# A fused polynomial attention, FFN and quantized FFN kernel on eight cores: rings for the weights, rounding by int16 conversion, GpSimd nearly empty

## The diff under test

The weights no longer lie in one buffer with shifted places. Up weights (11 pairs of two units) and down weights (10 groups of one or two units) each pass through a ring of 4 raw and a ring of 3 split slots; a load waits for the low half of the unit 4 before it, a split for the product 3 before it. The ternary gate and up weights have raw buffers of their own; the raw ternary down weights take gate's, once it is rounded. Rounding is the conversion of a scaled f32 to int16 in one instruction, with a second one that clips to bf16 (VectorE, and ScalarE for four pieces). GpSimd keeps `rstd`, the bf16 identity and the three `bit_total`; the high halves are all ScalarE's, the low halves all VectorE's, in batches. Down products stand between up products in TensorE's list. The q8 tiles are transposed by DMA instead of TensorE. The second tile of x is loaded on ScalarE's queue, ahead of the constants. The relu banks rotate over three pairs instead of two, and the warm-up matmuls at the start take another form. The core of the diff:

```diff
+S_AT = 1
+RAW_F, SPLIT_F = 4, 3
+RAW_D, SPLIT_D = 4, 3
+DG = [(0, 1), (1, 2), (3, 2), (5, 2), (7, 2), (9, 2), (11, 2), (13, 2), (15, 1), (16, 1)]
+HB = [(0, 1), (1, 2), (3, 2), (5, 2), (7, 2), (9, 1)]
+TB = [(0, 1), (1, 2), (3, 2), (5, 2)]
+DOWN_CHUNKS = [(0, 3), (3, 6), (6, 8), (8, 10), (10, 11)]
+ROUND_ACT = [(1, 0), (1, 1), (2, 0), (2, 1)]
+Q8T_PARTS = [(0, 6), (6, 11)]
+OUT_PARTS = [(0, 0, 512), (1, 0, 256), (1, 256, 512)]
...
+LOADS = [
...
+    ('x', 0), ('w', 0), ('d', 0), ('w', 1), ('d', 1), ('w', 2), ('w', 3),
+    ('w', 4), ('bit', 0, 0), ('w', 5), ('bit', 0, 1), ('w', 6), ('bit', 0, 2), ('w', 7), ('bit', 0, 3),
+    ('d', 2), ('bit', 1, 0), ('w', 8), ('bit', 1, 1), ('w', 9), ('bit', 1, 2), ('bit', 1, 3), ('d', 3),
+    ('w', 10), ('bit', 2, 0), ('d', 6), ('d', 4), ('d', 5), ('d', 7), ('bit', 2, 1), ('bit', 2, 4),
+    ('bit', 2, 2), ('d', 8), ('d', 9), ('bit', 2, 3),
 ]
...
+PE_ORDER = [
+    ('xt', 0), ('xt', 1), ('up', 0), ('xqt', 0), ('up', 1), ('up', 2), ('xqt', 1), ('up', 3),
+    ('up', 4), ('down', 0), ('up', 5), ('down', 1), ('up', 6), ('down', 2), ('up', 7), ('down', 3),
+    ('up', 8), ('down', 4), ('up', 9), ('down', 5), ('up', 10), ('down', 6), ('bp', 0), ('bp', 1),
+    ('down', 7), ('bp', 2), ('down', 8), ('bp', 3), ('down', 9), ('bp', 4), ('down', 10), ('bp', 5),
+    ('down', 11), ('down', 12), ('down', 13), ('down', 14), ('down', 15), ('down', 16), ('bd', 0), ('bd', 1),
 ]
...
 POOL_ORDER = [
+    ('rstd', 0), ('idb',), ('rstd', 1), ('bit_total', 0), ('bit_total', 1), ('bit_total', 2),
 ]
...
+        raw_f = region[:, 0:RAW_F * 1024].rearrange("p (s c) -> p s c", s=RAW_F)
+        split_f = region[:, RAW_F * 1024:RING_WORDS].bitcast(F16).rearrange("p (s h c) -> p s h c", s=SPLIT_F, h=2)
...
+        raw_d = sb("w_down_raw", [P, RAW_D, 2 * H], F32)
+        split_d = sb("w_down_split", [P, SPLIT_D, 2, 2 * H], F16)
+        raw_gd = sb("w_bit_raw_gate_down", [P, max(KC * I, NI * H)], F32)
+        raw_u = sb("w_bit_raw_up", [P, KC * I], F32)
+        WB = sb("w_bit", [P, 2, KC * I], BF16)
+        WBD = sb("w_bit_down", [P, NI * H], BF16)
...
+            def load_w(p):
+                j = FP[p]
+                if p >= RAW_F:
+                    sp.wait_ge(w_lo, p - RAW_F + 1)
+                if j == "s":
+                    src = w_s
+                elif j < NF - 1:
+                    src = w_f[:, 1024 * j:1024 * (j + 1)]
                 else:
-                    sp.dma_start(WF[:, first:first + 2, :].bitcast(F32)[:, :, 0:U_COLS[-1]],
-                                 w_f_tail.rearrange("p (u c) -> p u c", u=2)).then_inc(got_wf[j], 16)
+                    src = w_f_tail
+                sp.dma_start(raw_pair(p), src).then_inc(got_w[p], 16)
...
 def load_bit(m, k): ...
+                    if k == 0:
+                        for i in range(KC):
+                            rounded(sp, GATE, i)
...
+            def load_d(g):
+                o, c = DG[g]
+                if g >= RAW_D:
+                    sp.wait_ge(d_lo, g - RAW_D + 1)
...
+                sp.wait_ge(q8_ready, t + 1)
+                for n, (c0, c1) in enumerate(Q8T_PARTS):
+                    sp.dma_start_transpose(q8T[:, t, c0:c1, :], q8[:, t, P * c0:P * c1]).then_inc(q8T_ready[t][n], 16)
...
-            def rounded(m, k):
-                raw, _, rows = BITS[m][k]
-                pool.wait_ge(bit_mean, BIT_MEANS * (m + 1))
-                nc.gpsimd.tensor_scalar(raw, raw, rw[0:rows, m:m + 1], MAGIC, ALU.mult, ALU.add).then_inc(bit_round, 1)
...
+            def high_w(p):
+                act.wait_ge(got_w[p], 16)
+                if p >= SPLIT_F:
+                    act.wait_ge(up_ready, p - SPLIT_F + 1)
+                nc.scalar.mul(split_pair(p, 0), raw_pair(p), WS).then_inc(w_hi, 1)
+
+            def high_d(g):
+                act.wait_ge(got_d[g], 16)
+                if g >= SPLIT_D:
+                    act.wait_ge(down_done, sum(DG[g - SPLIT_D]))
+                nc.scalar.mul(split_group(g, 0), raw_group(g), WS).then_inc(d_hi, 1)
...
+            def rounds(m, k):
+                raw, dst, rows = piece(m, k)
+                act.wait_ge(bit_mean, BIT_MEANS * (m + 1))
+                nc.scalar.activation(dst.bitcast(I16), raw, ACT.Copy, scale=rw[0:rows, m:m + 1]).then_inc(bit_round_act, 1)
...
+            nc.scalar.dma_start(xin[:, 1, :], x.rearrange("(n p) h -> n p h", p=P)[1, :, :]).then_inc(got_x[1], 16)
+            nc.scalar.dma_start(idf[:, :], ident).then_inc(got_ident, 16)
             nc.scalar.dma_start(sc[:, :], scal.partition_broadcast(P)).then_inc(got_scalars, 16)
-            nc.scalar.dma_start(idf[:, :], ident).then_inc(got_ident, 16)
             nc.scalar.dma_start(lp[:, :], local_point).then_inc(got_lp, 16)
             act.wait_ge(const_ready, 1)
...
+            def low_w(p):
+                dve.wait_ge(w_hi, p + 1)
+                nc.vector.scalar_tensor_tensor(split_pair(p, 1), raw_pair(p), WS, split_pair(p, 0), ALU.mult,
+                                               ALU.subtract).then_inc(w_lo, 1)
...
+            def rounds(m, k):
+                raw, dst, rows = piece(m, k)
+                dve.wait_ge(bit_mean, BIT_MEANS * (m + 1))
+                nc.vector.tensor_scalar(dst.bitcast(I16), raw, rw[0:rows, m:m + 1], 1.0, ALU.mult,
+                                        ALU.min).then_inc(bit_round_dve, 1)
+
+            def clip(m, k):
+                _, dst, _ = piece(m, k)
+                rounded(dve, m, k)
+                nc.vector.tensor_scalar(dst, dst.bitcast(I16), 1.0, -1.0, ALU.min, ALU.max).then_inc(bit_clip, 1)
...
+            def t_lo(b):
+                o, c = TB[b]
+                dve.wait_ge(t_hi_ready, b + 1)
+                nc.vector.tensor_tensor(t_s[:, 1, o:o + c, :], t32[:, o:o + c, :], t_s[:, 0, o:o + c, :],
+                                        ALU.subtract).then_inc(t_lo_ready, 1)
...
+            def q8_rounded(t):
+                dve.wait_ge(scale_v, SCALE * (t + 1))
+                nc.vector.tensor_scalar(q8[:, t, 0:I].bitcast(I16), prod[:, t, :], qs[:, t:t + 1], None,
+                                        ALU.mult).then_inc(q8_round, 1)
+
+            def q8_clipped(t):
+                dve.wait_ge(q8_round, t + 1)
+                dve.wait_ge(pad_zero, 2)
+                nc.vector.tensor_scalar(q8[:, t, 0:I], q8[:, t, 0:I].bitcast(I16), 127.0, -128.0, ALU.min,
+                                        ALU.max).then_inc(q8_ready, 1)
...
-            warm_up(12)
-            pe.wait_ge(got_ident, 16)
-            for t in range(TT):
-                x_transposes(t)
-            warm_up(4)
+            for n in (512, 512, 512, 512, 256, 256, 256, 256):
+                nc.tensor.matmul(bank[7][:, 0:n], zeros[:, 0:128].bitcast(F32R), zeros[:, 0:n].bitcast(F32R), start=True, stop=True)
+            warm_up(6)
             for what, *n in PE_ORDER:
```

More of the change, by code:

```diff
@@ L108, in bass_kernel @@
     NM = G + 1
-    NU = 2 + 2 * NF
     ND = NM + NF
-    assert TT == 2 and H == 512 and local_point.shape[0] == P and TOK <= 256 and G == 6
+    assert TT == 2 and H == 512 and local_point.shape[0] == P and TOK <= 256 and G == 6 and NC == 3
+    FP = list(range(NF))
+    FP.insert(S_AT, "s")
+    NP = len(FP)
+    PAIR_OF = {j: p for p, j in enumerate(FP)}
+    P_ROWS = [P if j == "s" else F_TILES[j][1] for j in FP]
+    P_COLS = [2 * KC * n for n in P_ROWS]
+    D_ROWS = [P] * NM + [n for _, n in F_TILES]
+    GROUP_OF = {u: g for g, (o, c) in enumerate(DG) for u in range(o, o + c)}
+    H_BATCH_OF = {j: b for b, (o, c) in enumerate(HB) for j in range(o, o + c)}
+    T_BATCH_OF = {m: b for b, (o, c) in enumerate(TB) for m in range(o, o + c)}
     ctx = ExitStack()
@@ L207, in bass_kernel @@
         got_ident = sem("got_ident")
-        got_ws = [sem(f"got_ws{u}") for u in range(2)]
-        got_wf = [sem(f"got_wf{j}") for j in range(NF)]
+        got_w = [sem(f"got_w{p}") for p in range(NP)]
         got_bit = [[sem(f"got_bit{m}_{k}") for k in range(PIECES[m])] for m in range(3)]
+        got_d = [sem(f"got_d{g}") for g in range(len(DG))]
         stored = sem("stored")
@@ L259, in bass_kernel @@
         q8_round = sem("q8_round")
-        q8_v = sem("q8_v")
-        q8_tp = sem("q8_transposed")
-        q8T_ready = sem("q8T_ready")
+        q8_ready = sem("q8_ready")
+        q8T_ready = [[sem(f"q8T_ready{t}_{n}") for n in range(len(Q8T_PARTS))] for t in range(TT)]
         float_ready = sem("float_ready")
@@ L266, in bass_kernel @@
         out_ready = sem("out_ready")
-        def slot(t, u, part, lo=0, n=512):
-            return t[:, u, 512 * part + lo:512 * part + lo + n]
-        def raw_words(t, u, n=512):
-            return t[:, u + SHIFT, :].bitcast(F32)[:, 0:n]
-        U_COLS = [512, 512] + [KC * F_TILES[j // 2][1] for j in range(2 * NF)]
-        D_ROWS = [P] * NM + [n for _, n in F_TILES]
-        FIRST_OVER_UP = 4
-        D_LOADS = [(0, 1), (1, 2), (3, 2), (5, 2)] + [(o + NM, n) for o, n in spans(NF - 1, 3)] + [(ND - 1, 1)]
```

(140 more changed lines are left out.)

408 lines of the change are left out of this document (122 added, 286 removed).

## The computation

```python
xn = layernorm(x)
# 1: polynomial part and SwiGLU FFN, in float
approx_up = xn @ up_w.T
delta = xn @ gate_w.T - local_point
out = approx_up @ local_approx_output.T
for m in 1..6:                       # term m = delta^m / m! * approx_up, kept where |delta| <= 2.5 if m > 4
    out += term[m] @ fuse_weight[:, :, m - 1].T
out += (silu(xn @ ffn_gate_w.T) * (xn @ ffn_up_w.T)) @ ffn_down_w.T
# 2: quantized FFN
def bitlinear(x, w): m = mean(|w|); return x @ (clip(round(w / (m + eps)), -1, 1) * m).T
xq = int4_quant(xn)                  # round(x * sqrt7 / (mean|x| + eps)), clipped to -8..7
prod = bitlinear(xq, w_up) * relu(bitlinear(xq, w_gate)) ** 2
out2 = bitlinear(int8_quant(prod), w_down)   # scale 127 / max|prod| of each token
return x + out + out2
```

## Where the time went without the edit

| what | before |
|---|---|
| median of 3 runs | 165.36 us |
| the 3 runs | 165.09, 167.51, 165.36 us |
| span of the profiled execution, slowest core (the trace lists a span, no time beside it) | 162.6 us |
| spans of the 8 cores | 156.9 to 162.6 us |
| mean granted TensorE clock, die 0, die 1 (of full speed) | 0.790, 0.720 |
| busy: PE, DVE, ACT, POOL | 93.5, 92.0, 62.4, 62.0 us |
| DMA moved | 19.69 MB |

### One profiled run, no edit

How to read it: one execution, slowest core, us unless ns; L and a number is a source line. 1 busy time by engine, 2 the same in 40 slices (tenths; PEclk the granted TensorE clock), 3 DMA queues, 4 the chain that set the end, 5 groups by cost and what they waited for, 6 DMA issues and landing times.

```text
span 162.6 us, 1500 instructions; the slowest of 8 cores (156.9 to 162.6 us)
## 1 busy us (share of the span) xinstructions
PE 93.5 (58%) x498; PEld 54.0 (33%) x501; DVE 92.0 (57%) x156; ACT 62.4 (38%) x111; POOL 62.0 (38%) x64
## 2 busy tenths in 40 slices
PE   7689979800422766491000496399973688123693
PEld 2148868600211555370000142135431243010442
DVE  0579799400307999710020999527750718999712
ACT  3476698940111371431000666038790100713300
POOL 0142448000109999410002999402231029990000
PEclk9978999975555799969655579659999569965569
DMA  4899999998000000099600000087940000000003
GB/s 78 230 352 322 333 345 325 283 329 295 35 0 4 0 2 0 3 311 269 255 0 0 0 4 0 0 229 232 314 160 0 0 0 0 0 4 0 0 0 129
DMA packets 7511, 19.69 MB, mean 121 GB/s; under 512 B 912, under 2 KB 1552, under 8 KB 7504
## 3 DMA queue, kind: packets, MB, share of 16 engines
q1 hardware_dynamic: 7072, 19.53, 37.7%
q10 hardware_dynamic: 432, 0.07, 0.3%
HBM read 19.08 MB, written 0.52 MB: 121 GB/s over the span
## 4 chain that ended last, share of the span: by engine, by line
issue 38%; DVE 25%; POOL 14%; PE 9%; DMA 7%; ACT 4%; SPq 1%; POOLq 0%; DVEq 0%; ACTq 0%
DVE w_up_split L601 7%; DVE w_down_split L607 5%; DMA w_up_split<-in_w_s 5%; POOL w_down_split L429 4%; PE bank L829 4%; POOL w_down_split L407 3%; DVE w_bit L636 3%; POOL h_split L418 3%; DMA w_down_split<-in_w_poly 3%; PE bank L768 2%; DVE w_bit L634 2%; PE bank L754 2%; POOL w_bit_down_raw L429 2%; DVE term L658 1%; ACT w_up_split L470 1%
## 5 line engine op out<-in xcount | busy, mean ns | idle before, releaser
L754 PE MATMUL bank<-xT_split,w_up_split 128*128 128x256 f16 (+1 forms) x240 | 32.4, 298 | 24.3 <-DVE w_up_split L601 21.9
L754 PEld LDWEIGHTS bank<-xT_split,w_up_split 128*128 128x128 f16 (+1 forms) x240 | 25.8, 111 | 30.3 <-DVE w_up_split L601 12.5
L607 DVE SCALAR_TENSOR_TENSOR w_down_split<-w_down_split 128x512 f16<-128x512 f32 (+1 forms) x17 | 23.5, 1426 | 10.0 <-POOL w_down_split L407 9.9
L793 PE MATMUL bank<-w_down_split,h_split 128*128 128x512 f16 (+1 forms) x60 | 17.8, 451 | 11.5 <-DVE w_down_split L607 11.5
L601 DVE SCALAR_TENSOR_TENSOR w_up_split<-w_up_split 128x512 f16<-128x512 f32 (+1 forms) x22 | 18.8, 885 | 7.3 <-POOL w_up_split L399 6.8
L793 PE MATMUL bank<-w_down_split,term_split 128*128 128x512 f16 x42 | 11.5, 434 | 18.2 <-DVE w_down_split L607 18.1
L429 POOL TENSOR_SCALAR w_down_split<-w_down_split,r_w_mean 128x1376 f32<-128x1376 f32 x8 | 16.5, 2076 | 0.0
L407 POOL TENSOR_SCALAR w_down_split<-w_down_split 128x512 f16<-128x512 f32 (+1 forms) x10 | 6.9, 701 | 23.9 <-DMA w_down_split<-in_w_down 12.5
L619 DVE TENSOR_REDUCE w_abs_whole<-w_abs_total 128x1 f32<-128x4 f32 (+1 forms) x3 | 0.5, 157 | 25.9 <-POOL w_abs_total L424 25.9
L809 PE MATMUL bank<-w_bit,xqT 128*128 128x512 bf16 (+1 forms) x46 | 12.2, 422 | 4.8 <-DVE w_bit L636 3.9
L470 ACT ACTIVATE w_up_split<-w_up_split 128x512 f16<-128x512 f32 x13 | 7.9, 626 | 17.4 <-DVE w_up_split L601 13.8
(11 more groups left out here) (86 smaller groups left out, 139.0 us busy)
## 6 DMA issues: line engine op xcount, KB each, us to landing
w_up_split<-in_w_f SPq DMA_DIRECT2D x9, 512.0 KB, 16.4
w_down_split<-in_w_bg SPq DMA_DIRECT2D x4, 688.0 KB, 13.9
w_down_split<-in_w_bu SPq DMA_DIRECT2D x4, 688.0 KB, 21.1
w_down_split<-in_w_down SPq DMA_DIRECT2D x3, 768.0 KB, 11.8
w_down_split<-in_w_poly SPq DMA_DIRECT2D x3, 512.0 KB, 7.5
w_bit_down_raw<-in_w_bd SPq DMA_DIRECT2D x2, 768.0 KB, 10.6
w_bit_down_raw<-in_w_bd SPq DMA_DIRECT2D x2, 512.0 KB, 9.1
xin<-in_x SPq DMA_DIRECT2D x2, 256.0 KB, 5.0
```

The costliest lines, as they stand in the source:

```text
L607: nc.vector.scalar_tensor_tensor(slot(WD, u, 1)[0:rows, :], raw_words(WD, u)[0:rows, :], WS, slot(WD, u, 0)[0:rows, :], ALU.mult, ALU.subt ...
L754: ins = nc.tensor.matmul(to, slot(WF, u, wp, n * k, n), xT[:, xp, k, :], start=(k == 0 and wp == xp), stop=(k == KC - 1 and wp == 1))
L793: ins = nc.tensor.matmul(acc[t][:, :], a, slot(WD, u, wp)[0:rows, :], start=(u == 0 and ap == wp), stop=(u == ND - 1 and ap == 1))
```

## A guess before measuring

TensorE was to bound the body: 90.8 us of work, 3.6 us at the start, 8 us at the end and 12 us of stalls gave a 114 us span; with 3 us more, 117 us, range 106 to 130.

## Timing with the edit

Run time went down by 40.2%.

| what | before | after |
|---|---|---|
| median | 166.11 us (4 runs) | 99.16 us (4 runs, 98.89 to 103.13) |
| ratio, 95% interval | | 0.598 [0.594, 0.602] |
| profiled execution: time, span of the slowest core | span 162.6 us | 99.02 us, span 97.2 us |
| busy PE, DVE, ACT, POOL | 93.5, 92.0, 62.4, 62.0 us | 78.2, 71.0, 61.9, 4.0 us |
| PE idle in the span | 69.1 us | 19.0 us |

The account below looks back on a forecast made before the run.

Parts of the forecast that it names:

- The stopped transfers: Weight transfers of the kernel before stop from 45 to 67 and 122 to 142 us, raw weights awaiting another matrix's memory.
- Rounding in one conversion: In the body, rounding becomes one conversion instead of two passes; no separate size was given.
- GpSimd out of VectorE's way: GpSimd no longer works beside VectorE in the body; down weights' low halves save about 13 us, VectorE ends near 75 us.
- TensorE bounds the body, with 12 us of stalls: After the change TensorE limits the body; an estimated 12 us of stalls, since each ring still holds the queue at times.
- TensorE's work, 90.8 us: TensorE's 93.53 busy us of the kernel before, less twice 1.35 us of q8 transposes that go to the DMA.
- The start, 3.6 us without TensorE work in the first 20: An estimated 3.6 us without TensorE work within the kernel's first 20 us, added to the sum.
- The end, 8 us: Chain from the last product to the transposed q8, ending in a DMA round trip, partly under down products: 8 us.
- The way to the other side: 13 loads waiting for ring slots each expose a 4.28 us landing: 56 us on 107, 163 us; no over-2% gain.
- between span and time: 3 us added to the 114 us span to get the kernel's time.

## Review

### Why the prediction was wrong

The forecast was 117 us, 106 to 130; the time is 99.16 us. The direction was right, the size was not. Two things failed. In the sum, the term for TensorE's work, 90.8 us taken over from the kernel before, measured 78.2 us, and the 12 us of stalls measured 2.9 us. And the account of the kernel before lacked the main cause of its idle time. That cause is no term of the sum, which was built up from the kernel after, so it does not explain why the number was off; it explains where most of the 67 us came from.

**The main cause.** The prediction put the idle time of before down to weights waiting for the memory of another matrix, and to rounding on GpSimd with a slow VectorE beside it. Most of what came off was GpSimd changing six times between elementwise work and the partition all-reduce. It stood idle 50.6 us in these changes, and 40.4 us of them lay on the chain that ended last. With the three all-reduces done by TensorE instead, the kernel before took 125.3 us instead of 166.7: 41 of the 67 us. With one 128x1 subtraction ahead of each all-reduce the kernel after took 127.0 us instead of 99.2. The chain showed "issue 38%" and the list of waits "POOL w_abs_total <- issue: 28.5", and neither was followed up.

**The stopped transfers.** The prediction named two stops, 45 to 67 us and 122 to 142 us, and gave one cause for both. For the first it is right: the first down load was issued at 66.42 us, when the last gate piece was clipped. But that came late because two of the changes stood ahead of it. For the second it is wrong: SyncE issued the last weight load at 108.6 us, and after 122 us none was left to bring. The other stop that a clipped matrix ended, up to the load at 103.7 us, had been passed over:

```profile
80.00:100.00 20.00, 8.30 (x30) 3.36 (x30) 11.58 (x16) 7.75 (x11) 11.99 (x9) 0.61 0.01 1
```

With the waits of the loads kept, but the all-reduces on TensorE and rounding by int16, the kernel before took 108.3 us. With these waits put back into the kernel after, it took 115.7 us, 16.6 us more, part of which is the order of its lists; so what they cost by themselves stays open.

**Rounding in one conversion.** Right as a mechanism, and a real but smaller share: alone it took the kernel before to 153.2 us (13.5 us off), and on top of the removed all-reduces 15.8 us came off (57.2 us less than before for both, 41.4 us for the first alone).

**GpSimd out of VectorE's way.** Right: VectorE's low halves of the down weights took 23.5 us before and 10.6 us after, 12.9 us less where about 13 was forecast, and VectorE ended at 71.0 us busy, where about 75 was forecast. But the 1426 ns that the prediction took for a 128x512 piece is a mean that one instruction makes: the median is 693 ns, and the last piece took 7.35 us, on all eight cores, while GpSimd rounded the down weights:

```profile
137.74 4.40 POOL L429 TENSOR_SCALAR w_bit_down_raw<-w_bit_down_raw,r_w_mean 128x1536 f32<-128x1536 f32 x4
137.79 7.35 DVE L607 SCALAR_TENSOR_TENSOR w_down_split<-w_down_split 96x512 f16<-96x512 f32 x1 [0.51 <-POOL w_down_split L407]
```

With the rounding passes gone from GpSimd and the all-reduces kept, no low half of the down weights took over 1.17 us. The Trainium skill (GPSIMD Engine Reference, section Key points) says that GpSimd shares its SBUF interfaces with VectorE and gets in the way of VectorE instructions with two SBUF inputs, which the low half is; the 7.35 us agree with that.

**TensorE bounds the body, with 12 us of stalls.** Right as to the bound; the stalls were put too high. TensorE is idle 2.9 us from 20 to 88 us.

**TensorE's work, 90.8 us.** This is the term that was mis-sized most: it measured 78.2 us, 12.6 less. The down products had 17.8 + 11.5 us before and take 24.4 us, the ternary products 12.2 and now 9.7, with the same shapes; 1.8 us are the other form of the warm-up matmuls (6.9 and 5.1 us). The granted clock moved: 0.78 of full speed on average on the profiled core before, 0.895 after. One stretch of before, and twelve up products ahead of it and in it:

```profile
41.40:49.00 7.60, 2.74 (x12) 1.65 (x12) 1.49 (x7) 1.31 (x3) 0.00 (x0) 0.50 0.02 8
30.63 1.47 PE L754 MATMUL bank<-xT_split,w_up_split 128*128 128x256 f16 x12 [0.22 <-DVE w_up_split L601]
43.01 2.74 PE L754 MATMUL bank<-xT_split,w_up_split 128*128 128x256 f16 x12 [10.91 <-DVE w_up_split L601]
```

After 10.91 idle us the clock stood at 0.50, its 1.2 GHz level, and twelve products took 2.74 us that had taken 1.47; after, from 60 to 88 us with TensorE busy almost throughout, it is 0.99 to 1.00, the 2.4 GHz level. The busy time of before thus held time bought by its own gaps, and the sum took it over unchanged. The gaps are not all of it. In the kernel before with the all-reduces on TensorE, four cores had a mean clock of 0.88 to 0.93 and 82.3 to 85.9 us of TensorE work, but the other four stayed at 0.77 to 0.79 and 93.6 to 95.9 us; what held these down is not shown.

**The start, 3.6 us without TensorE work in the first 20.** It was 11.3 us. The kernel after ends on an all-reduce, so each execution begins with a change back, and the first `rstd`, which the normalized x and so all of TensorE's products wait for, comes at 14.10 us though its input was there at 7.03. With one elementwise instruction at the end of GpSimd's list the first `rstd` came at 6.73 us, TensorE was idle 6.7 us in the first 20, and the kernel took 96.75 us. So 4.6 of the 7.7 us by which this term was too low come from the same kind of change as the main cause; behind it stood a wait for the scalars.

**The end, 8 us.** This was meant as time without TensorE work between the last product and the transposed q8. That chain went from 80.77 to 91.06 us, 10.3 us, but most of it ran under down products: TensorE waited 2.2 us for the transposes. The sum had no term for what follows TensorE's last instruction, 2.6 us. Together they are the 4.8 us of idle TensorE from 88 us on.

**The way to the other side.** Thirteen loads that each expose their landing: it did not happen. ScalarE waited for ring loads of the up weights 5.5 us in all, 4.3 of them for the first at the start. The prediction's sum for this case was also off: 117 us less 12 us of stalls is 105 us, not 107, and with 56 us gives 161 us, which would be a gain of 2.6%.

The sum, then: TensorE's work 12.6 us less, stalls 9.1 us less, the start 7.7 us more, 4.8 us of idle TensorE at the end instead of 8, and 2.0 instead of 3 us between span and time; 117 becomes 99.

### What to carry to other kernels

Read "issue" idle time of GpSimd around a partition all-reduce as a cost of the order of its list, and count the changes; the MODIFY_POOL_CONFIG pairs in the trace show where they begin. Group one kind of work, do the reduction on another engine, or place the change where nobody waits for GpSimd, the end of the kernel included. Before pricing a rewrite by busy times, ask what the busy engine's clock would be without its gaps. Before multiplying a mean by a count, look at the median and the longest. When transfers stop, follow what releases them, and ask whether any were left, before calling the memory the cause.

### What the runs showed of the hardware

A change of GpSimd between elementwise operations and the all-reduce took these times, from its last operation to the next. In each case a MODIFY_POOL_CONFIG pair stands at the beginning:

| kernel and change | us | DMA share meanwhile |
|---|---|---|
| after with one subtraction ahead of each all-reduce, ahead of the 1st | 13.71 | 0.94 |
| the same, ahead of the 2nd | 9.85 | 0.66 |
| the same, ahead of the 3rd | 6.13 | 0.00 |
| before, ahead of the 1st all-reduce | 12.87 | 0.95 |
| before, behind the 1st | 7.74 | 0.02 |
| before, ahead of the 2nd | 9.79 | 0.88 |
| before, behind the 2nd | 6.82 | 0.00 |
| before, ahead of the 3rd | 5.85 | 0.05 |
| before, behind the 3rd | 7.50 | 0.00 |
| after, at its start, up to the first `rstd` | 13.19 | 0.78 |
| after with one subtraction at the end of GpSimd's list, ahead of it | 7.19 | 0.26 |

It took 5.9 to 7.7 us with the DMA engines mostly quiet, and 9.8 to 13.7 us while weights streamed. That the streaming is what lengthens it fits these eleven rows, but was not tried by itself. The Trainium skill (GPSIMD Engine Reference, section Instruction dispatch) says that the first call to a freshly loaded kernel pays a load of "approximately 6 µs", with no visible profile instruction. The quiet changes towards the all-reduce, 5.85 and 6.13 us, agree, the quiet changes back are 0.8 to 1.7 us longer, and the ones beside streaming weights are longer still. That the idle time here is such a load, no run shows.

The change begins behind the last operation and not when the next one is due. In the kernel after with a subtraction ahead of each all-reduce, the changes back ran under GpSimd's waits for the sums, and the next subtraction followed its sums within 0.3 us.

The state survives the execution: a kernel that ends on the all-reduce starts its next execution with the change (first `rstd` at 14.10 us, on the other cores at 11.1 to 14.2), one that ends on elementwise work does not (6.73 us, on the others 5.4 to 7.8).
